# Post and routing in groups of two to four tiles, chunked loads, interleaved small operations, and a reordered start of the experts

### What is the reference?

```python
x = x + _L0_gnn_ref(_layernorm(x, axis=-1), edge_index, edge_type_64, ...)
x = x + _L0_ffn_ref(_layernorm(x, axis=-1)[None], ...)[0]

# end of the graph layer
w = ex / denom[dst]
agg = jax.ops.segment_sum(w[:, :, None] * V[src], dst, num_segments=N)
msgs = jnp.where(deg[:, None, None] > 0, agg, V)
out = msgs.reshape(N, H * D) @ Wo + bo
x = out + node_features
return (x - mu) / jnp.sqrt(var + 1e-05) * gamma + beta

# experts, D=256, E=8, H=1024
logits = xt @ Wr + br
top_p, top_idx = jax.lax.top_k(jax.nn.softmax(logits, axis=-1), 2)
weights = top_p / top_p.sum(axis=-1, keepdims=True)
xe = xn[None, :, :] * ln_g[:, None, :] + ln_b[:, None, :]
h = jax.nn.gelu(jnp.einsum('end,edh->enh', xe, W1) + b1[:, None, :], approximate=False)
y = jnp.einsum('enh,ehd->end', h, W2) + b2[:, None, :]
out = (weights[:, :, None] * sel).sum(axis=1)    # sel: y of the two chosen experts
```

### What does the change do?

Post's groups become 2, eleven times 4, and 3 tiles. Own, x1 and xb are loaded in chunks of 8 tiles that no longer follow the groups, and chunk 0 is asked for at the end of the edge stage; W1's buffer is allocated before that stage for it. The sums have three buffers of four tiles (two of seven before), the results `y` four (three of seven before). The operations of choosing and placing, which stood as one linked run each, are dealt out one by one, five to a round, between the large operations. The ranks are counted with bf16 matmuls (f32 before), and the two products and two reductions of placing become one each. In the experts stage SP loads the four first lines before the first `gb` records, ACT issues the weights of experts 4 to 7 once four lines have come (SP before), four gathers run ahead (three before), and VectorE starts step 0 before it makes the later indices.

```diff
             walk(sp, 0, LAST + 7, body, period=8, head=1, tail=7)
+            load_own(sp, a, g, 0, g.own_in)
+            load_x1(sp, a, g, 0, g.x1_in)
+            load_xb(sp, a, g, 0, g.xb_in)
...
-SIZES = (7, 7, 7, 7, 7, 7, 4, 3)
+SIZES = (2,) + (4,) * 11 + (3,)
 GROUPS = len(SIZES)
 FIRST = tuple(sum(SIZES[:i]) for i in range(GROUPS))
 LAST = tuple(f + n - 1 for f, n in zip(FIRST, SIZES))
 GMAX = max(SIZES)
+CHUNK = 8
+CHUNKS = -(-NT // CHUNK)
 Y_LAG = 2
+AHEAD = 6
+SUMS, YS_KEPT = 3, 4
...
 MIX_AT = turns_after(lambda i: LAST[i] + Y_LAG + 2)
-TURN_AT = turns_after(lambda i: MIX_AT[LAST[i]] + 3)
-CHOOSE_AT = tuple(TURN_AT[LAST[i]] + 3 for i in range(GROUPS))
-PLACE_AT = tuple(c + 1 for c in CHOOSE_AT)
-ROUNDS = PLACE_AT[-1] + 1
+TURN_AT = turns_after(lambda i: MIX_AT[LAST[i]] + 2)
+GAPS = 5
+PICKS, SPOTS = 16, 3
+SPOT_FROM = PICKS + 2
+
+
+def choose_from():
+
+    at = []
+    for i in range(GROUPS):
+        at.append(max(TURN_AT[LAST[i]] + 3, at[-1] + 4 if at else 0))
+    return tuple(at)
+
+
+CHOOSE_AT = choose_from()
+ROUNDS = CHOOSE_AT[-1] + -(-(SPOT_FROM + SPOTS) // GAPS)
...
+def chunk_of(g, c, k):
+
+    at = E // 2 * KD * H + k * CHUNK * D
+    weights = g.w2e if c % 2 else g.w1e
+    return weights[:, at:at + CHUNK * D].rearrange("p (t d) -> p t d", d=D)
+
+
+def load_own(eng, a, g, c, sem):
+
+    n = in_chunk(c)
+    for h in range(HEADS):
+        eng.dma_start(chunk_of(g, c, 0)[h * WIN:(h + 1) * WIN, 0:n, :].rearrange("n t (w d) -> n (t w) d", d=HD),
+                      rows(a["kvtab"], c * CHUNK * P, n * P)[:, D + h * HD:D + (h + 1) * HD]
+                      .rearrange("(w n) d -> n w d", n=WIN)).then_inc(sem, 16)
+
+
+def load_x1(eng, a, g, c, sem):
+
+    n = in_chunk(c)
+    eng.dma_start(chunk_of(g, c, 1)[:, 0:n, :],
+                  rows(a["xx"], c * CHUNK * P, n * P)[:, 0:D].rearrange("(t p) d -> p t d", p=P)).then_inc(sem, 16)
...
-    st = [sb(f"st{i}", [P, GMAX, WPT, VW]) for i in two]
+    st = [sb(f"st{i}", [P, GMAX, WPT, VW]) for i in range(SUMS)]
...
-    h1, h2, both = ([sb(f"{x}{i}", [P, GMAX, E]) for i in two] for x in ("h1", "h2", "both"))
+    off, sel = sb("off", [P, GMAX, E]), sb("sel", [P, 2, GMAX, E])
+    hot = [sb(f"hot{i}", [P, 2, GMAX, E]) for i in two]
+    both = [sb(f"both{i}", [P, GMAX, E], BF16) for i in two]
...
+            for n in range(AHEAD):
                 load_sums(n)
-            load_own(1)
-            load_x1(1)
-            load_xb(0)
-            load_xb(1)
+            load_own(sp, a, g, 1, own_in[1])
+            load_x1(sp, a, g, 1, x1_in[1])
+            load_xb(sp, a, g, 1, xb_in[1])
             for r in range(ROUNDS):
-                if GMAX + r < NT:
-                    load_sums(GMAX + r)
+                if AHEAD + r < NT:
+                    load_sums(AHEAD + r)
+                for c in range(2, CHUNKS):
+                    if r == chunk_end(c - 2) + 1:
+                        sp.wait_ge(fix_ok, chunk_end(c - 2) + 1)
+                        load_own(sp, a, g, c, own_in[c % 2])
+                    if r == chunk_end(c - 2) + Y_LAG + 1:
+                        sp.wait_ge(y_ok, chunk_end(c - 2) + 1)
+                        load_x1(sp, a, g, c, x1_in[c % 2])
+                    if r == MIX_AT[chunk_end(c - 2)] + 1:
+                        sp.wait_ge(x2_ok, chunk_end(c - 2) + 1)
+                        load_xb(sp, a, g, c, xb_in[c % 2])
                 for i in range(GROUPS):
-                    if i >= 2 and r == LAST[i - 2] + 1:
-                        load_own(i)
-                    if i >= 2 and r == LAST[i - 2] + Y_LAG + 1:
-                        load_x1(i)
                     if r == MIX_AT[LAST[i]] + 1:
                         store_x2(i)
-                        if i + 2 < GROUPS:
-                            load_xb(i + 2)
                     if r == TURN_AT[LAST[i]] + 1:
...
+            def choose(i, k):
+
                 n, p, at = SIZES[i], i % 2, span(i)
...
+                top, half = (top1, top2)[k >= 9], (k >= 9) * 1
+                scores = (lg, lg2)[half]
+                hit = hot[p][:, half, 0:n, :]
+                wait(v, picked, PICKS * i + k)
+                if k == 0:
+                    v.wait_ge(pl_ok, LAST[i] + 1)
+                    v.wait_ge(sd3_ok, i + 1)
+                    last = v.tensor_tensor(lg[:, 0:n, :], pl[:, 0:n, :], sd3[:, at, None].to_broadcast([P, n, E]), ALU.mult)
+                elif k == 1:
+                    last = v.tensor_tensor(lg[:, 0:n, :], lg[:, 0:n, :], each(g.br), ALU.add)
+                elif k == 2 or k == 8:
+                    last = v.tensor_reduce((top1, top2)[k == 8][:, 0:n], (lg, lg2)[k == 8][:, 0:n, :], AX.X, ALU.max)
...
+                elif k == 13:
+                    last = v.tensor_tensor(both[p][:, 0:n, :], hot[p][:, 0, 0:n, :], hot[p][:, 1, 0:n, :], ALU.add)
+                elif k == 14:
+                    last = v.tensor_reduce(more[:], both[p][:, 0:n, :].rearrange("p t e -> p e t"), AX.X, ALU.add)
+                else:
+                    wait(v, pin_ok, i)
+                    last = v.tensor_tensor(ran[1 - p][:], ran[p][:], more[:], ALU.add)
+                last.then_inc(picked, 1)
...
+            def spot(i, k):
+
...
+                wait(v, spotted, SPOTS * i + k)
+                if k == 0:
+                    v.wait_ge(pin_ok, i + 1)
+                    last = v.tensor_tensor(off[:, 0:n, :], pin[:, 0:n * E].rearrange("p (t e) -> p t e", e=E),
+                                           ecap[:, None, :].to_broadcast([P, n, E]), ALU.add)
+                elif k == 1:
+                    last = v.tensor_tensor(sel[:, :, 0:n, :], hot[p][:, :, 0:n, :], off[:, None, 0:n, :].to_broadcast([P, 2, n, E]), ALU.mult)
+                else:
+                    with nc.allow_low_precision(reason="positions are whole numbers below 2 ** 24"):
+                        last = v.tensor_reduce(pos[:, :, at], sel[:, :, 0:n, :], AX.X, ALU.add)
+                last.then_inc(spotted, 1)
...
+            def between(r, k):
+
+                for i in range(GROUPS):
+                    if (r, k) in ((FIRST[i] - 1, 3), (FIRST[i] - 1, 4)):
+                        dens(i, k - 3)
+                    if (r, k) == (LAST[i] + Y_LAG + 1, 0):
+                        mean_of(i)
+                    if (r, k) == (LAST[i] + Y_LAG + 2, 0):
+                        rs1_of(i)
+                    if (r, k) in ((MIX_AT[LAST[i]] + 2, 0), (MIX_AT[LAST[i]] + 2, 1)):
+                        scales(i, k)
+                    step = GAPS * (r - CHOOSE_AT[i]) + k
+                    if 0 <= step < PICKS:
+                        choose(i, step)
+                    if SPOT_FROM <= step < SPOT_FROM + SPOTS:
+                        spot(i, step - SPOT_FROM)
+
...
             for r in range(ROUNDS):
                 if r < NT:
                     msg_of(r)
+                between(r, 0)
                 for n in due(MIX_AT, r):
-                    if n in FIRST:
-                        mean_of(group_of(n))
                     yg_of(n)
+                between(r, 1)
                 if r < NT:
                     fix_of(r)
+                between(r, 2)
                 for n in due(MIX_AT, r):
                     x2_of(n)
+                between(r, 3)
                 if 0 <= r - Y_LAG < NT:
                     y_of(r - Y_LAG)
-                for i in range(GROUPS):
-                    if i and r == FIRST[i] - 1:
-                        dens(i)
-                    if r == MIX_AT[LAST[i]] + 1:
-                        scales(i)
-                    if r == CHOOSE_AT[i]:
-                        choose(i)
-                    if r == PLACE_AT[i]:
-                        place(i)
+                between(r, 4)
...
+                pe.wait_ge(picked, PICKS * i + 14)
+                if i:
+                    pe.wait_ge(spotted, SPOTS * (i - 1) + 1)
+                nc.tensor.matmul(pin[:, 0:n * E], tri[:], flat[:, 0:n * E], start=True, stop=False)
                 for k in range(1, n):
-                    nc.tensor.matmul(pin[:, k * E:n * E], g.ones[:], flat[:, 0:(n - k) * E], start=False, stop=False)
-                nc.tensor.matmul(pin[:, 0:n * E].rearrange("p (t e) -> p t e", e=E), g.ones[:], ran[p][:, None, :].to_broadcast([P, n, E]),
+                    nc.tensor.matmul(pin[:, k * E:n * E], ones[:], flat[:, 0:(n - k) * E], start=False, stop=False)
+                nc.tensor.matmul(pin[:, 0:n * E].rearrange("p (t e) -> p t e", e=E), ones[:], ran[p][:, None, :].to_broadcast([P, n, E]),
                                  start=False, stop=True).then_inc(pin_ok, 1)
...
-                    if r == CHOOSE_AT[i]:
+                    if r == CHOOSE_AT[i] + 2:
                         ranks(i)
...
-            for n in range(6):
+            for n in range(4):
                 load(Step(0, n, YS))
-                if n < 4:
-                    load_gb(Step(0, n, YS))
+            for n in range(4):
+                load_gb(Step(0, n, YS))
```

(142 more changed lines are left out.)

99 lines of the change are left out of this document (39 added, 60 removed).

### What does the profiler show before the change?

How to read it: one execution, slowest core, us unless ns; L and a number is a source line. 1 busy time by engine, 2 the same in 40 slices (tenths; PEclk the granted TensorE clock), 3 DMA queues, 4 the chain that set the end, 5 groups by cost and what they waited for, 6 DMA issues and landing times. The chain is left out here.

```text
span 2657.7 us, 79730 instructions
## 1 busy us (share of the span) xinstructions
PE 2084.6 (78%) x23420; PEld 1688.5 (64%) x23421; DVE 1560.0 (59%) x4620; ACT 1173.2 (44%) x4600; POOL 1466.7 (55%) x1414
## 2 busy tenths in 40 slices
PE   2886777777777777777777456762999999999997
PEld 1553555555565555565556335552888888888886
DVE  5442788888888888888888545641333333333332
ACT  0553555555555555555555346531333333233332
POOL 2333777777777777777777202471344444444443
PEclk7998899999999999999999777756999999999999
DMA  4777999999999999999999699634222222222221
GB/s 119 248 252 235 286 302 299 300 300 299 299 301 298 300 300 299 299 300 299 300 300 299 164 227 230 139 77 153 32 36 37 37 34 35 37 36 35 34 36 29
DMA packets 489352, 507.71 MB, mean 191 GB/s; under 512 B 135575, under 2 KB 407704, under 8 KB 489142
## 3 DMA queue, kind: packets, MB, share of 16 engines
q0 software_dynamic: 102208, 286.18, 36.7%
q1 hardware_dynamic: 381814, 212.25, 28.5%
q10 hardware_dynamic: 5248, 8.39, 1.0%
HBM read 406.00 MB, written 100.60 MB: 191 GB/s over the span
## 5 line engine op out<-in xcount | busy, mean ns | idle before, releaser
L639 POOL DMA_INDIRECT edges_kv<-kvtab,g_idx x980 | 937.2, 956 | 315.7 <-issue 227.1
L1450 ACT ACTIVATE experts_hT<-experts_ph,experts_gb 128x128 f32<-128x128 f32 x840 | 239.4, 367 | 569.2 <-PE experts_ph L1472 569.2
L1367 POOL DMA_INDIRECT out<-experts_y,experts_to x105 | 246.8, 2350 | 413.8 <-DVE experts_y L1413 409.1
L1472 PE MATMUL experts_ph<-experts_xT,experts_w1t 128*128 128x128 f32 x3360 | 396.7, 277 | 0.0
L1472 PEld LDWEIGHTS experts_ph<-experts_xT,experts_w1t 128*128 128x128 f32 x3360 | 388.1, 194 | 0.1
L709 ACT ACTIVATE edges_prT<-edges_ppT 128x512 f32<-128x512 f32 x245 | 146.3, 597 | 539.1 <-PE edges_ppT L784 472.7
L1483 PE MATMUL experts_py<-g_w2e,experts_hT 128*128 x1680 | 380.1, 379 | 0.8 <-issue 0.8
L717 ACT ACTIVATE edges_pr<-edges_psc,edges_nm 128x128 f32<-128x128 f32 x980 | 346.2, 365 | 9.6 <-DVE edges_nm L662 9.6
L749 PE MATMUL edges_prel<-edges_oh,g_relp 64*128 64x256 bf16 x1470 | 125.0, 275 | 283.9 <-DVE edges_oh L653 283.9
L1483 PEld LDWEIGHTS experts_py<-g_w2e,experts_hT 128*128 128x128 f32 x1680 | 311.2, 190 | 39.1 <-issue 1.2
L689 DVE TENSOR_TENSOR edges_kT<-edges_pk,edges_rt 128x512 f32<-128x512 f32 x490 | 315.8, 686 | 25.7 <-PE edges_pk L762 7.8
(11 more groups left out here) (193 smaller groups left out, 2826.9 us busy)
## 6 DMA issues: line engine op xcount, KB each, us to landing
edges_q<-qtab SPq DMA_DIRECT2D x980, 64.0 KB
acctab<-edges_acc SPq DMA_DIRECT2D x245, 130.0 KB
edges_dt<-dts SPq DMA_DIRECT2D x245, 64.0 KB
edges_kv<-kvtab,g_idx POOLq DMA_INDIRECT x980
xx<-nodes_xo SPq DMA_DIRECT2D x49, 256.0 KB, 2.2
kvtab<-nodes_kv SPq DMA_DIRECT2D x49, 256.0 KB, 2.6
qtab<-nodes_qo SPq DMA_DIRECT2D x49, 256.0 KB, 2.8
g_w1e<-xx SPq DMA_DIRECT2D x12, 896.0 KB
```

The costliest lines, as they stand in the source:

```text
L639: pool.indirect_dma_start(out=kv[n % 8][:, i, :], out_offset=None, in_=a["kvtab"], in_offset=bass.IndirectOffsetOnAxis(ap=g.idx[:, 4 * n + ...
L1367: pool.indirect_dma_start(out=a["out"], out_offset=bass.IndirectOffsetOnAxis(ap=to[t.slot][:, 0:1], axis=0), in_=y[t.slot][:], in_offset=N ...
L1450: last = act.activation(hT[b][:, m, :], ph[b][j][:, m % 4, :], ACT.Gelu, bias=gb[t.slot % 4][:, 2 * KD + m:2 * KD + m + 1])
L1472: last = nc.tensor.matmul(ph[b][j][:, m % 4, :], w1t[b][:, c * H + m * P:c * H + (m + 1) * P], xT[b][:, c, :], start=(c == 0), stop=(c == ...
```

### How long did it take before?

| what | before |
|---|---|
| median time | 2660.77 us (2659.26 to 2661.11, 3 runs) |
| the profiled execution's time, its span | 2659.46 us, 2657.7 us |
| PE busy | 2084.6 us (78%) |
| DVE busy | 1560.0 us (59%) |
| ACT busy | 1173.2 us (44%) |
| POOL busy | 1466.7 us (55%) |

### What was expected?

The prediction took post's middle as bound by transfers (DMA share 0.95) and its end by a chain of small dependent operations. Savings of 7 + 25 + 10 + 14 = 56 us off 2660.8 gave 2605 us, range 2570 to 2640.

### Did it help?

Change in run time: -2.8%.

The changed kernel takes 2587.44 us (median of 4 runs, 2583.61 to 2588.16) against 2660.94 us for the kernel before (median of 4 runs, one more than stood ahead of the prediction): a ratio of 0.9719, with a 95% interval of 0.9703 to 0.9736, or 73.5 us off. The forecast was 2605 us in a range of 2570 to 2640. The spans are 2657.7 and 2584.6 us, 73.1 us apart. Six marks on the two timelines split that difference. The msg is post's first operation for a tile, the division of its edge sums; the tables are the last thing that post computes; the stretch between the last msg and the tables is called the drain.

What follows compares the result with a forecast made beforehand.

Steps and rivals of the forecast that it cites:

- the steady expert loop stays: Experts stage, loop after its start: claimed to stay as it was, so no gain was counted there.
- the scatters end 13 us after the tables, with six in the last group 10 less: Post's end: GpSimd's scatters, one every 1.27 us, end 13 us after the tables; 6 in the last group save 10 us.
- the drain falls from 70 to 45 us: Post, last msg to tables: 19 rounds left instead of 24, no linked burst, one-pass rank matmuls; 25 us less.
- the start gives 7 us: Post's start: small first group and chunk 0 asked for in the edge stage let first tiles go earlier; 7 us.
- four gathers ahead give 14 us at the experts' start: Experts' first steps: four gathers ahead fill most of a 16 us hole, ACT's weight issue gives some back; 14 less.
- The way to the other side: Post: with two xn buffers ACT waits for xn's store, 6 us in each of 11 groups; 2671 us, slower 0.05.
- Post's three terms: Post, the stage that normalizes and routes: start 7 us, drain 25 us and scatters 10 us less.

### Why was the prediction right, and where it was not?

The forecast was 56 us off, 2605 us; measured were 73.5 us, 2587.44 us, inside the range. The sum had four terms, 42 us in post and 14 us at the experts' start, and one sentence that the steady expert loop stays.

**The main cause.** Two things make 58 of the 73 us, and both are about when GpSimd can launch. In post (the stage that normalizes and routes the tiles), it launches 98 scatters at a pitch of 1.27 us, 123 us of work, and it is the last engine to finish; with small groups the first positions exist at 1586 us, with groups of seven at 1642 us, and post's last scatter moved from 1801.88 to 1773.05 us, 28.8 us. With groups of seven put back into the changed kernel it was at 1800.36 us again. In the experts loop, a gather issued one step earlier is launched 9.6 us ahead of the transpose that reads its rows instead of 3.0 us, with some 2.8 us needed from launch to landing, and a step takes 7.26 us where it took 7.56: 29.6 us over 100 steps.

**Step "the steady expert loop stays": wrong, and the largest error.** The change to four gathers ahead was priced at the start of the stage alone. In the kernel before, TensorE waited for gathered rows in 47 steps between 1900 and 2640 us, 19.2 us in all, and such a step took 7.88 us where its neighbours took 7.25 (medians), 0.6 us longer. With the loop's gather alone moved behind the scatter-add again, the step went back to 7.58 us and the whole to 2624 us; with four gathers ahead as the only change to the old kernel, the step fell to 7.25 us and the time to 2624 us, 39 us off. The sign was in the chain of waits before, where transfers of xs stood beside the two products with 5.5% of the span.

**Step "the scatters end 13 us after the tables, with six in the last group 10 less": wrong in mechanism.** The scatters were read as a tail behind the tables. They were the limit: in the kernel before GpSimd had run all but 1.3 us without a gap since 1731 us, long before the tables. The sign was there: at 1760 to 1790 us GpSimd had 24 launches in 30 us, as many as a pitch of 1.27 us allows. The count was wrong too: the last group has three tiles, so six scatters, in both kernels, and when its positions were written 13 launches had still to start before, and 18 after. The tail did not shrink but grew from 13.6 to 19.2 us. What sets the end is GpSimd's last long wait and the launches left then: 1731 us and 56 before, 1694 us and 62 after, 1691 us and 84 with groups of seven put back. At 1.27 us each this gives 1801, 1771 and 1797 us for the start of the last; measured were 1801.88, 1773.05 and 1800.36. Twelve scatters added to the changed kernel moved the end of post by 15.0 us and the tables by nothing.

**Step "the drain falls from 70 to 45 us": near in size (39.4 us), not right in what it is worth.** The schedule's constants leave 23 rounds behind the last tile's before and 20 after, where the prediction counted 24 and 19. With the old groups put back and the interleaved operations and bf16 ranks kept, the tables were still 19.6 us earlier than in the kernel before, and the last scatter 1.5 us earlier; the kernel took 2611.7 us, 24 us more than with small groups. A shorter drain pays only where the scatters can follow. So interleaving, bf16 ranks and chunked loads, without the small groups, bought next to nothing at post's end. What the small groups would give without the others was not measured. What bf16 ranks give beside them is not settled: with f32 ranks the kernel took 6.4 us more, with intervals that overlap; the drain was 5.8 us longer, which the scatters hid, and the whole loss lies ahead of the drain, 3.2 us of it ahead of post, where the code is the same.

**Step "the start gives 7 us": the size was off, 3.8 us.** The first msg (the first operation on a tile) came 9.5 us earlier (1520.73 against 1530.20 us), the last one 3.8 us earlier. The rest was lost in the middle, where the DMA share is 0.98; that the transfers took it back, as the prediction said of a part of it, is argued and not shown. With groups of seven put back, and the loads still asked for in the edge stage, the first msg came at 1530.84 us: the earlier start comes with the small groups.

**Step "four gathers ahead give 14 us at the experts' start": right, 14.7 us.** The four gathers alone gave 9.0 us in the kernel before, since the fifth still waited there until the last weights had landed. That ScalarE, issuing the weights, gives some back holds: steps 0 and 1 are 11.5 us apart, 5.5 before. The loads in another order and the weights landing sooner more than made up for it, but no run took these apart.

**The way to the other side**, a wait of ScalarE for the store of xn in each group, did not show: in post ScalarE's waits after the change are for y (51.2 us), TensorE's transposes (53.3 us) and the scales of a group (2.5 us), none for a store.

Post's three terms added to 42 us where 28.8 came, and the loop added 29.6 that were not in the sum. That the total came out within the range is luck in part: these errors have opposite signs.

### What carries over to other kernels?

Where a stage ends with a queue of launches on one engine, count them: the end of its last long wait, plus the launches left then times the pitch, gives the end. If it matches, it pays to give that engine its work earlier, and a shorter end of the other engines' work stays hidden. In a loop where an in-order engine issues both a prefetch and a write-back that waits for results, compare the time from the prefetch's launch to its use with the time that it takes to land. Here one step more of distance removed waits of 0.4 us on average and was worth 0.6 us in every second step. Price every part of a change at each place where it acts: a constant in a prelude often is in the loop too.

### What did the runs show of the hardware?

The plain indirect transfers of 128 rows held GpSimd for about the same time, whatever the row holds: the scatters of 8 bytes a row took 0.98 us before the change (mean of 98), with 0.30 us to the next, and the gathers of 1 KB a row 0.98 us (median). The accumulating scatter-add of 1 KB rows took 2.54 us (median). The Trainium skill, in "DMA: Bandwidth & Descriptors", section "SWDGE vs HWDGE vs iDMA", says that for GpSimd's transfers a core in software computes the descriptors; equal times for unequal bytes agree with that. Its section "Anatomy of one DMA — SWDGE (gpsimd) path" calls descriptor generation a small, variable part of a transfer's fixed cost. No row here shows descriptor generation by itself; the launch as a whole held GpSimd for 0.98 us, and 98 of them with their gaps of 0.30 us took it some 123 us. The same section's fit, 2.0 us plus the bytes divided by 436e3, gives an estimate of 2.3 us for a gather of 131072 bytes; the chain of waits before shows 2.71 to 3.00 us from the launch's start to TensorE's release in the loop, and the measurement decides.

After the change the granted clock was 0.50, the lower level of 1.2 GHz, from 1730 to 1790 us, where TensorE was busy for 13.90 us at first and then not at all (from 1710 to 1730 us it was 0.90, with TensorE busy for 14.76 of the 20 us). The first 32 hidden matmuls, at 1795.83 us, took 6.26 us at a mean granted clock of 0.58, against 3.74 us in the loop at 1.00.
